# The last pair of channels convolved in two halves of time, and the second stage reordered to take those halves first

**Profile.** One profiled execution on the slowest core, in us unless ns is written; L12 is line 12 of the kernel. 1 busy time (PEld: TensorE's weight loads), 2 busy tenths in 40 slices (PEclk: granted clock), 3 DMA queues, 4 the chain that ended last, 5 costly groups with the idle time before them and its releaser, 6 DMA issues.

```text
span 411.2 us, 6572 instructions
## 1 busy us (share of the span) xinstructions
PE 386.0 (94%) x2170; PEld 254.6 (62%) x2170; DVE 309.3 (75%) x577; ACT 236.6 (58%) x321; POOL 124.0 (30%) x163
## 2 busy tenths in 40 slices
PE   2199999999999999999999999998999999999994
PEld 1078878887887888788788878874323333332331
DVE  6878788877977877877878776442777777877876
ACT  4674854656657547547556553543576666566562
POOL 7301001042011012002100101211567667666665
PEclk9999999999999999999999999999999999999999
DMA  5477999799899799899897898935488998898994
GB/s 113 131 234 253 284 230 312 198 290 316 237 283 308 204 285 279 233 310 261 215 341 223 232 330 225 292 69 166 133 285 255 288 282 281 256 291 277 266 298 166
DMA packets 92463, 102.12 MB, mean 248 GB/s; under 512 B 9110, under 2 KB 75934, under 8 KB 92430
## 3 DMA queue, kind: packets, MB, share of 16 engines
q1 hardware_dynamic: 59870, 85.55, 69.1%
q10 hardware_dynamic: 32560, 16.16, 14.0%
HBM read 67.77 MB, written 33.85 MB: 247 GB/s over the span
## 4 chain that ended last, share of the span: by engine, by line
PE 84%; DMA 5%; DVE 5%; issue 2%; ACT 2%; POOL 1%; ACTq 0%; SPq 0%; DVEq 0%
PE ps_y L873 37%; PE ps_y L938 13%; PE ps_t L946 12%; PE ps_y L870 8%; PE ps_y L890 8%; PE ps_t L822 6%; DMA xc<-xcd 2%; DMA wf<-kr 1%; DVE z L806 1%; PE ps_k L829 1%; DMA xc<-xin 1%; POOL z L469 1%; ACT wh L520 1%; DMA ld<-in_L_cond_log_dt 1%; DMA kr<-krow 0%
## 5 line engine op out<-in xcount | busy, mean ns | idle before, releaser
L873 PE MATMUL ps_y<-wh,xh 128*128 128x384 f32 (+2 forms) x320 | 109.6, 342 | 0.2
L572 ACT ACTIVATE wf<-ps_y,cols 128x512 f32<-128x512 f32 x128 | 77.6, 688 | 54.5 <-PE ps_y L938 54.4
L873 PE MATMUL ps_y<-wl,xh 128*128 128x384 f32 (+2 forms) x320 | 104.3, 326 | 0.0
L873 PE MATMUL ps_y<-wh,xl 128*128 128x384 f32 (+2 forms) x320 | 104.1, 325 | 0.0
L469 POOL TENSOR_TENSOR z<-z,xc 128x512 f32<-128x512 f32 x63 | 80.0, 1270 | 45.2 <-DVE z L806 45.1
L507 ACT COPY xf<-ps_t 128x1024 f32<-128x1024 f32 x31 | 31.5, 1015 | 99.2 <-PE ps_t L822 99.2
L444 POOL TENSOR_TENSOR wb<-ws,cols 64x128 f32<-64x128 f32 x64 | 26.9, 421 | 159.4 <-DVE xin L742 110.6
L806 DVE SCALAR_TENSOR_TENSOR z<-ps_t,b_col,tmask 128x512 f32<-128x512 f32 x64 | 47.7, 746 | 32.0 <-PE ps_t L946 32.0
L738 DVE TENSOR_TENSOR wl<-wf,wh 128x896 fp32r<-128x896 f32 x63 | 67.9, 1085 | 3.4 <-ACT wh L520 3.0
L938 PE MATMUL ps_y<-xc,wb 64*128 64x512 f32 x256 | 63.9, 615 | 1.9 <-DMA xc<-xin 0.9
L695 DVE TENSOR_TENSOR xl<-ps_t,xh 128x1024 fp32r<-128x1024 f32 x32 | 39.2, 1224 | 34.5 <-ACT xh L508 34.5
(11 more groups left out here) (130 smaller groups left out, 304.4 us busy)
## 6 DMA issues: line engine op xcount, KB each, us to landing
wf<-kr SPq DMA_DIRECT2D x31, 1024.0 KB, 7.5
xcd<-xin SPq DMA_DIRECT2D x126, 128.0 KB, 6.0
out<-z SPq DMA_DIRECT2D x31, 512.0 KB, 5.2
xc<-xcd SPq DMA_DIRECT2D x30, 512.0 KB, 4.3
xin<-in_x ACTq DMA_DIRECT2D x116, 128.0 KB, 5.9
xin<-in_x SPq DMA_DIRECT2D x12, 128.0 KB, 3.2
wf<-kr SPq DMA_DIRECT2D x2, 512.0 KB, 4.9
ws<-in_L_cond_W_sess SPq DMA_DIRECT2D x2, 256.0 KB, 5.9
```

Source lines behind the costliest of these rows:

```text
L572: nc.scalar.activation(hid[:, k % 4, b, :], ps_h[:, k % 2, b, :], ACT.Gelu, bias=cols[:, k // 2, b:b + 1]).then_inc(hid_done, 1)
L873: last = nc.tensor.matmul(dst, v[:, xs, h, cols], lags(w, (2 * k + h) % 4, c, duos), start=(c == 0 and t == 0), stop=False)
```

**Old kernel.**

| | us |
|---|---|
| median of 3 runs | 413.19 (412.94 to 414.65) |
| the profiled execution | 412.95, its span 411.2 |
| TensorE busy | 386.0 (94% of the span) |
| VectorE, ScalarE, GpSimd busy | 309.3, 236.6, 124.0 |
| TensorE busy in 272.00 to 279.40 (the last pair convolved) | 7.40 |
| TensorE busy in 300 to 320 (stage two) | 19.96 |
| last matmul of stage one ends; first `hidden` starts | 279.42; 282.91 |
| an issue of `move_part` on ScalarE, median | 0.535 |

**Task.**

```python
# x: (64, 64, 1024) = batch, channel, time
K = S4D kernel of 1024 taps for each channel, plus D at lag 0
y = causal_convolution(x, K) * (time < itok_B_78_3631[b])
x = x + y                                   # stage one
xm = x * (channel < _lenS2[b])
h = gelu(einsum('bct,bch->bht', xm, W_sess[session[b]]) + b_sess[session[b]])
out = einsum('bht,hs->bst', h, W2) + b2
x = x + out * (time < _lenS[b])             # stage two
```

**Patch.** The last pair's convolution is done in two parts. First, both channels' upper half of the PSUM columns, which is the first half of time, goes to the bank `ps_t` with its own, narrower matmuls. VectorE merges it and raises `y_half`; both queues move these halves to `xc`. Then the lower half of the columns is done in `ps_y`, merged, moved and stored. Stage two takes its first four steps in the order: pair 0 first half, pair 1 first half, pair 0 second half, pair 1 second half (`place`); the counts after which a slot is loaded again or a pair is stored follow it (`steps_of`). The filler matmuls are left out.

```diff
         def finish_last(queue, g):
             for h in range(2):
+                queue.wait_ge(y_half, 1 + h)
+                for n in range(2):
+                    move_part(queue, C - 2 + h, g, n, first_part, direct_rows)
+            for h in range(2):
                 queue.wait_ge(y_done, C - 1 + h)
-                move_part(queue, C - 2 + h, g, 0)
-                if h == 0:
-                    move_part(queue, C - 2 + h, g, 1)
+                move_part(queue, C - 2 + h, g, 0, rest_part, direct_rest)
                 store_part(queue, PAIRS - 1, h, g)
-                if h == 1:
-                    move_part(queue, C - 2 + h, g, 1)
+                move_part(queue, C - 2 + h, g, 1, rest_part, direct_rest)
+
+        def place(k):
+
+            return (k % 2, k // 2) if k < 4 else (k // 2, k % 2)
...
+        def steps_of(q):
+
+            return 3 + q if q < 2 else 2 * q + 2
...
             def load_pair(q):
-                need(sp, out_done, 2 * (q - PG) + 2)
+                need(sp, out_done, steps_of(q - PG) if q >= PG else 0)
...
             def store_pair(q):
-                sp.wait_ge(out_done, 2 * q + 2)
+                sp.wait_ge(out_done, steps_of(q))
...
             def keep_pair(i, k):
+                if i * PG + k == PAIRS - 1:
+                    for n in range(4):
+                        h, part = n % 2, slice((n // 2) * 2 * P, (n // 2 + 1) * 2 * P)
+                        if n < 2:
+                            dve.wait_ge(half_conv, h + 1)
+                        else:
+                            dve.wait_ge(conv_done, C - 1 + h)
+                        nc.vector.copy_predicated(
+                            xin[:, (PAIRS - 1) % XRING, h].rearrange("p m t -> p (m t)")[:, part], keep[:, h, part],
+                            (ps_t[:, h, ::-1] if n < 2 else ps_y[:, (2 * k + h) % 4, ::-1])[:, part]).then_inc(y_half if n < 2 else y_done, 1)
+                    return
...
+                if i * PG + k == PAIRS - 1:
+                    middle = DUOS // 2
+                    for h in range(2):
+                        pe.wait_ge(wl_done, C - 1 + h)
+                        duo_product(h, 0, middle)
+                    for h in range(2):
+                        negative(h, middle)
+                    for h in range(2):
+                        for c in range(1, CH - 2 * middle - 1):
+                            last = duo_product(h, c, middle)
+                        last.then_inc(half_conv, 1)
+                    for h in range(2):
+                        for c in range(SPLIT):
+                            duo_product(h, c, 0, middle)
+                        negative(h, 0, middle)
+                        for c in range(SPLIT, CH - 1):
+                            last = duo_product(h, c)
+                        last.then_inc(conv_done, 1)
+                    return
...
-            pe.wait_ge(xl_done, PAIRS)
-            for _ in range(3):
-                nc.tensor.matmul(ps_o[:, 0, :], ident[:], xf[:, 0, 0, :], start=True, stop=True)
-
-
-            pe.wait_ge(y_done, C)
+            pe.wait_ge(y_done, C - 2)
...
                 if k == 0:
                     pe.wait_ge(early_rows, 32)
                     pe.wait_ge(late_rows, 32)
-                    pe.wait_ge(direct_rows[0], 128)
-                elif k == 2:
-                    pe.wait_ge(direct_rows[1], 128)
-                elif k % 2 == 0 and q > 1:
+                if k < 2:
+                    pe.wait_ge(direct_rows[q], 128)
+                elif k < 4:
+                    pe.wait_ge(direct_rest[q], 64)
+                elif k % 2 == 0:
                     pe.wait_ge(xc_loaded[q % PG], 16 * (q // PG + (q % PG > 1)))
+                if k == 1:
+                    pe.wait_ge(y_done, C)
```

More of the change, by code:

```diff
@@ L197, in build_program @@
         y_stored = [sem(f"y_stored{n}") for n in range(XRING)]
+        half_conv = sem("half_conv")
+        y_half = sem("y_half")
         direct_rows = [sem(f"direct_rows{n}") for n in range(2)]
+        direct_rest = [sem(f"direct_rest{n}") for n in range(2)]
         xc_loaded = [sem(f"xc_loaded{n}") for n in range(PG)]
@@ L220, in store_part, with move_part, columns @@
                             ).then_inc(y_stored[q % XRING], 16)
-        def move_part(queue, c, g, n):
+        def move_part(queue, c, g, n, part, done):
             h = c % 2
-            to = xc[c:c + C + 1:C, n, :].rearrange("b (m v t) -> b m v t", v=2, t=P)[:, :, g ^ h, :]
-            queue.dma_start(to, xin[g * B + 2 * n:g * B + 2 * n + 2, (c // 2) % XRING, h]
-                            ).then_inc(direct_rows[n], 16)
+            to = xc[c:c + C + 1:C, n, :].rearrange("b (m v t) -> b m v t", v=2, t=P)[:, part, g ^ h, :]
+            queue.dma_start(to, xin[g * B + 2 * n:g * B + 2 * n + 2, (c // 2) % XRING, h, part]).then_inc(done[n], 16)
+        whole_row, first_part, rest_part = slice(0, DUOS), slice(0, DUOS // 2), slice(DUOS // 2, DUOS)
         def finish_last(queue, g):
             for h in range(2):
+                queue.wait_ge(y_half, 1 + h)
+                for n in range(2):
+                    move_part(queue, C - 2 + h, g, n, first_part, direct_rows)
+            for h in range(2):
                 queue.wait_ge(y_done, C - 1 + h)
-                move_part(queue, C - 2 + h, g, 0)
-                if h == 0:
-                    move_part(queue, C - 2 + h, g, 1)
+                move_part(queue, C - 2 + h, g, 0, rest_part, direct_rest)
                 store_part(queue, PAIRS - 1, h, g)
-                if h == 1:
-                    move_part(queue, C - 2 + h, g, 1)
+                move_part(queue, C - 2 + h, g, 1, rest_part, direct_rest)
+        def place(k):
+            return (k % 2, k // 2) if k < 4 else (k // 2, k % 2)
+        def columns(k):
+            half = place(k)[1]
+            return slice(half * HALF, (half + 1) * HALF)
+        def steps_of(q):
+            return 3 + q if q < 2 else 2 * q + 2
         def stores_of(n, pairs):
@@ L467, in _ @@
                 pool.wait_ge(z_done, k + 1)
-                m, half = k // 2, slice((k % 2) * HALF, (k % 2 + 1) * HALF)
+                m, half = place(k)[0], columns(k)
                 nc.gpsimd.tensor_tensor(z[:, m % ZRING, half], z[:, m % ZRING, half], xc[:, m % PG, half], ALU.add
@@ L560, in _ @@
                     for g in range(2):
-                        move_part(act, c, g, n)
+                        move_part(act, c, g, n, whole_row, direct_rows)
             for n in range(XRING):
@@ L572, in _ @@
                     nc.scalar.activation(hid[:, k % 4, b, :], ps_h[:, k % 2, b, :], ACT.Gelu,
-                                         bias=cols[:, k // 2, b:b + 1]).then_inc(hid_done, 1)
+                                         bias=cols[:, place(k)[0], b:b + 1]).then_inc(hid_done, 1)
         @block.vector
@@ L793, in time_mask @@
                 need(dve, z_done, k - 1)
-                nc.vector.tensor_scalar(tmask[:, k % 2, :], ps_row[:, k % 2, :], cols[:, k // 2, 3:4], None, ALU.is_lt
+                nc.vector.tensor_scalar(tmask[:, k % 2, :], ps_row[:, place(k)[1], :], cols[:, place(k)[0], 3:4], None, ALU.is_lt
                                         ).then_inc(tmask_done, 1)
@@ L798, in _ @@
             for k in range(STEPS):
-                m, half = (k // 2) % ZRING, slice((k % 2) * HALF, (k % 2 + 1) * HALF)
+                m, half = place(k)[0] % ZRING, columns(k)
                 if k + 1 < STEPS:
@@ L860, in conv, with own_bank, lags @@
                 need(pe, y_done, i * GROUP + (2 * k - 2))
-                def lags(w, n, c, duos):
+                def own_bank(h, low):
+                    return ps_y[:, 2 * (k % 2) + h, :] if low == 0 else ps_t[:, h, :]
+                def lags(w, n, c, low, high):
                     own = w[:, n, :].rearrange("p (m v t) -> p m v t", v=2, t=P)
[L863 to L867, removed]
+                    return own[:, (c + 1) // 2 + low:(c + 1) // 2 + high, (c + 1) % 2, :]
@@ L868, in duo_product @@
+                def duo_product(h, c, low=0, high=DUOS):
+                    high = min(high, (CH - c) // 2)
+                    dst = own_bank(h, low)[:, low * P:high * P].rearrange("p (m t) -> p m t", t=P)
                     cols = slice(c * B, (c + 2) * B) if h == 0 else slice((CH - 2 - c) * B, (CH - c) * B)
                     if c >= SPLIT:
-                        return nc.tensor.matmul(dst, xf[:, xs, h, cols], lags(wf, 2 * k + h, c, duos),
+                        return nc.tensor.matmul(dst, xf[:, xs, h, cols], lags(wf, 2 * k + h, c, low, high),
@@ L871, in duo_product @@
                                                 start=False, stop=(c == CH - 2))
                     for t, (w, v) in enumerate(((wh, xh), (wl, xh), (wh, xl))):
-                        last = nc.tensor.matmul(dst, v[:, xs, h, cols], lags(w, (2 * k + h) % 4, c, duos),
-                                                start=(c == 0 and t == 0), stop=False)
```

(20 more changed lines are left out.)

**Forecast.** TensorE was taken as the limit, the end set by stage two's start and later matmul waits: 413.2 + 0 (start) + 1.75 (pair 4 wait) = 415.0 us, 8 times in 10 between 413.3 and 416.5.

**Outcome.** The edit cost 0.99% of the run time.

The changed kernel took 417.55 us (median of 8 runs, 415.29 to 419.07) against 413.12 us: a ratio of 1.0099, 95% interval 1.0075 to 1.0123. The profiled execution took 418.53 us, its span 416.8, which is 5.6 us longer than the 411.2 of before and so 1.2 us more than the medians differ by.

What follows compares the result with a forecast made beforehand.

Steps and rivals of the forecast that it cites:

- The main cause: Stage two, ninth hidden step: load of pair 4 waits for the third addition, lands at 298.8; TensorE waits about 1.75 us.
- the median landing of 4.2 us: Loads of batch pairs 2 and 4: each was taken to need 4.2 us, putting pair 4's landing at 298.8 us.
- The dropped filler costs nothing: Between convolution and stage two: the dropped filler matmuls end before the hand-over's waits and cost nothing, 0 us.
- The net at the start is zero: Start of stage two: gelu half a microsecond earlier, but the gain doesn't last, as pair 2 lands near 289.4; net 0.
- ScalarE's issuing: Ahead of the first gelu: ten issues from 277.86 us, in sum 5.6 us, end near 283.5 instead of gelu at 284.08.
- The load of batch pair 2: After ScalarE's last store lands at about 285.2 us, it takes 4.2 us, ending near 289.4; rows were wanted at 289.5.
- The split convolution was taken to cost nothing: Last pair's convolution: its extra, narrower matmuls end before the hand-over's waits and cost nothing, 0 us.

**Why the prediction was wrong, and where it was right.**

**The main cause was right: the new order frees the slot of pair 0 one step late.** Under it, pair 0's second half is the third step, so the load of pair 4 into the same slot waits for the third addition instead of the second. The prediction had TensorE wait about 1.75 us for it. In the changed kernel that load left after the third addition, at 297.77 us, landed 4.74 us later, and TensorE waited 2.4 us. With the new order put into the kernel before and nothing else, the time rose from 412.91 to 416.25 us, with a wait of 2.33 us. With the order taken out of the changed kernel, the time fell from 417.55 to 415.50 us, or from 417.46 to 414.39 us with the filler matmuls in place. So of the loss of 4.4 us the order makes the largest single part: 2.05 to 3.3 us in three comparisons.

**Its size was off by 0.65 us**, mostly because the load was taken at the median landing of 4.2 us. It took 4.74 us here and 4.66 us with the order alone, and its matmul started another 0.14 us later. The Trainium skill ("DMA: Bandwidth & Descriptors", "Anatomy of one DMA") splits a transfer, on GpSimd's path, into about 2 us of fixed cost and a part that grows with the bytes. These transfers are issued by SyncE and ScalarE, so its fit needn't hold for them, but here too a large part did not shrink with the bytes: row transfers cut from 4 KB to 2 KB still took 2.25 us to land, against 2.58 us (the changed kernel with the old order, against the kernel before).

**"The dropped filler costs nothing" was one of the two steps that failed.** The prediction gave no price to idle time of TensorE beyond its length. In the changed kernel TensorE idled 2.1 us ahead of the third step and then ran at the lower clock level for about 3 us: 5.65 us for work that took 4.09, so 1.56 us lost. With the old order, the filler put back was worth 1.1 us (415.50 to 414.39), and the mean granted clock was 0.995 or less in one of 12 executions, in place of 10 of 12. With the new order kept, the filler took the first dip out of the trace, but another followed the wait for pair 4, and the time stayed at 417.46 us. So the clock was lost after either of two gaps, and the new order makes the second.

In the 8 runs of the changed kernel, the two with a mean clock of 0.997 took 415.29 and 415.37 us, near the 415.0 us predicted; the six with 0.993 or 0.994 took 417.0 to 419.07 us. That the two come so near is luck as far as is known: the late start and the wait for pair 4 add 3.98 us in the one trace there is, and these two lost 2.2 us in all.

**"The net at the start is zero" was the other, off by 1.57 us.** The prediction rightly had ScalarE's issuing, and not the rows, hold the first gelu, but ended it near 283.5 us. ScalarE began its ten issues at 278.99 us, 1.1 us later than taken, and needed 6.6 us for them, not 5.6. The gelu started at 285.64 us instead of 284.08, and the third `hidden` step at 286.96 instead of 285.39. The load of batch pair 2, which the prediction had leave at about 285.2 us, left at 286.96. That ScalarE's issuing held the gelu is read from the trace; no run took that alone away. SyncE was issuing in the same stretch; whether that slows ScalarE's issues was not tried.

**The split convolution was taken to cost nothing.** It took 9.1 us in place of 7.3 (272.33 to 281.46, before 272.14 to 279.41). About half of the added 1.9 us lies in the fp32r products (5.84 us in place of 4.91): the first half of the time has matmuls of 128 columns that follow one another at 0.11 us, hardly faster than 0.12 us for 256 columns. Another 0.72 us lies in the products of `negative`, which come in three portions instead of one (1.73 us in place of 1.01). In the changed kernel this hid behind ScalarE's issuing. It showed when the old order and the filler were back and SyncE issued the early halves: TensorE then had no gap from the convolution through the filler to the second step, and the time was 414.58 us, still 1.4 us above the kernel before. What the longer convolution costs there without the filler behind it was not tried. The early halves never paid in any form tried.

For the profiled execution the sum is: start 1.57, clock 1.56, wait for pair 4 2.41, together 5.54 of 5.6 us.

**What to carry to other kernels.**

When an order of steps is changed, follow each buffer to its last reader: with a ring of four slots and half a microsecond of slack, freeing one slot a step later put 2.3 us on the path, and a finer grain of loading moved the wait to the next slot rather than ending it. Moving data earlier gained nothing here, where the engine that must act on it also issues the transfers: its ten issues took 6.6 us; count them before counting landings. And price a new gap on TensorE above its length: in some executions the matmuls after a gap of about 2 us ran at the lower clock for about 3 us.

**What was not expected of the hardware.**

TensorE's clock fell after a stall of about 2 us in some cases and not in others. In the changed kernel it was 0.50 from 288.1 to 290.1 us, behind 2.1 us idle; in the same trace it stayed at 1.00 behind 2.41 us idle, as it did behind 2.33 us idle in the profiled run of the kernel before with the new order alone. With the filler put back into the changed kernel it fell behind 2.2 us idle. What decides was not settled. The dip came about a microsecond after TensorE had resumed, so the slow rows stand behind the gap, not at its end.

It is a part of why the times scatter: 415.29 to 419.07 us over the 8 runs of the changed kernel, while of 24 runs of the kernel before 21 lay within 412.47 to 413.54 us. Another part lies at the end: behind TensorE's last matmul the span went on for 4.8 or 4.9 us in six of the eight profiles, and for 6.7 and 6.6 us in two: those of the changed kernel with only the filler back, and with the filler and the old order back. The cause of that stays open.
